# Routed experts of a mixture-of-experts layer in units of two blocks, with the weights as stationary operand

## The chip, the cores and the metric

The kernel runs on one core of one Trainium2 chip. The time is that of the whole program on the device, in microseconds (us), of the slowest core, here the only one. A core has five engines with queues of their own: TensorE (PE in the profile; PEld is its loading of stationary operands, PEq or PEldq its sequencer), VectorE (DVE), ScalarE (ACT), GpSimd (POOL) and SyncE (SP). They meet through semaphores. The matrix products run in f16 pairs: each f32 operand is split into a high and a low f16 part, and a product is three matmuls, high with high, high with low and low with high.

## The reference

16 sequences of 512 tokens of 256 channels, 8192 tokens in all. The first half is a causal attention of 16 heads on a layer-normed input, with a residual. The second half is the part that is changed, a shared expert and eight routed experts of inner width 512, of which each token takes its two best:

```python
def _swiglu(x, wg, wu, wd):
    return jax.nn.silu(x @ wg) * (x @ wu) @ wd
...
tk_probs, tk_idx = jax.lax.top_k(probs, TOP_K)
tk_probs = tk_probs / (jnp.sum(tk_probs, axis=-1, keepdims=True) + EPS)
onehot = tk_idx[..., None] == jnp.arange(NUM_EXPERTS)[None, None, :]
w = jnp.sum(tk_probs[..., None] * onehot.astype(tk_probs.dtype), axis=1)
out = _swiglu(xf, sWg, sWu, sWd)
for e in range(NUM_EXPERTS):
    out = out + w[:, e:e + 1] * _swiglu(xf, Wg[e], Wu[e], Wd[e])
```

## The kernel before

**Attention** comes first and is untouched. **The shared stage** follows: 64 blocks of 128 tokens pass the shared expert; beside them the routing is computed, the expert weights are split, and POOL scatters each token's number and weight into a table `tok_d` sorted by expert. The table is read back into `tok_rows`.

**The routed stage** handles the 16384 pairs of token and expert. Each expert's tokens fill blocks of 128, so that a block belongs to one expert. There are `BLOCKS` = 136 blocks, since the number that is needed depends on the data. With the reference's inputs the experts have 2049, 2274, 2171, 2365, 2119, 1642, 1520 and 2244 tokens, which fill 17, 18, 17, 19, 17, 13, 12 and 18 blocks: 131, and the last five are empty. Taken in twos of one expert they are 63 pairs and 5 single blocks.

For each block k, POOL gathers 128 rows of 512 f16 values (high and low) by an indirect DMA into one of four slots of `xrow` (`gather`, L764). PE transposes them (`transpose_rows`, L1776) into a PSUM bank, VectorE copies them to `xt` (`take_rows`, L1404). PE computes gate and up with the transposed rows as the stationary operand and the weights moving, 512 columns a matmul (`gate`, `up`; all their matmuls are recorded at L1516, in `products`). ScalarE takes the SiLU (L934), VectorE multiplies (`hidden`, L1418) into the f32 tile `hb`. PE transposes `hb` in four f32 transposes (`transpose_hidden`, L1801). ScalarE copies the high part (L941), VectorE the low part (L1409), both reading the transposed values from PSUM. PE multiplies with the down weights, 12 matmuls of 256 columns (`down`). ScalarE scales the result by the token's weight into `ysb` (`result`, L977), and POOL adds the 128 rows to the output by an indirect DMA with addition (`add`, L774 to L788).

**The order.** Every engine has its order written out in a `routed` function: PE does, in the body of block n, the hidden transposes of n-1, gate and up of n, the row transposes of n+1, down of n-1. POOL's order is `gather(k+3)`, then `add(k)`, for each k, and its instructions are unrolled. A gather waits until PE has transposed the block that was in its slot (`xT_in`). `add(k)` waits until `add(k-2)` has landed. When block k is the first of an expert, or lies past the last one used, it waits also for `add(k-1)`, because two blocks of different experts may hold the same token; that threshold is read from a table, `blk_wait` (L783). It waits for ScalarE's result (`y_out`) too. PE, VectorE and ScalarE run the blocks in a loop of four per turn. The address of an expert's weights is a register, loaded per block (L1871), and PE's sequencer works out an address (`ISA` in the order, FUSED_REGOPS in the trace) before most matmuls with `wbuf`.

Of the kernel before, what the change touches and what calls it, by code (L numbers as in the profile page):

```python
# [44 lines left out]
def build(nc, x, w_attn, b_attn, w_proj, b_proj, ln_scale, ln_bias, gate_w, Wg, Wu, Wd, sWg, sWu, sWd, rope, out):  # L45
# [18 lines left out]
    BLOCKS += BLOCKS % 2  # L64
    CC, HC = C // P, HID // P
# [17 lines left out]
    with ExitStack() as ctx:  # L83
# [98 lines left out]
        htl = sb("htl", [P, HC, P], F16)  # L182
        ysb = sb("ysb", [P, ROWS_AHEAD, C], F32)
# [34 lines left out]
        blk_cmp = sb("blk_cmp", [1, BLOCKS, E - 1], F32)  # L218
        blk_f = sb("blk_f", [1, BLOCKS], F32)
        blk_off = sb("blk_off", [1, BLOCKS], I32)  # L220
        blk_new = sb("blk_new", [1, BLOCKS, E - 1], F32)
        blk_first = sb("blk_first", [1, BLOCKS], F32)
        blk_turn = sb("blk_turn", [1, BLOCKS], F32)
        blk_wait = sb("blk_wait", [1, BLOCKS], I32)
# [3 lines left out]
        ps_r = bank[6:8]  # L228

# [386 lines left out]
        def _(pool):  # L616
# [157 lines left out]
            def add(k):  # L774
# [18 lines left out]
            for k in range(ROWS_AHEAD - 1):  # L793
                gather(k)
# [11 lines left out]
        def _(act):  # L806
# [173 lines left out]
            def routed(n, slot, turn, prev, nxt):  # L980
                if prev:
                    high(n - 1)
# [936 lines left out]
```

## Time and profile before

| | us |
|---|---|
| runs | 1857.8, 1861.85, 1862.31 |
| median | 1861.85 |
| the profiled execution's own time | 1864.24 |
| its span, first to last instruction | 1862.4 |
| PE busy (share of the span) | 1683.4 (90%) |
| PE loads busy | 1026.5 (55%) |
| VectorE busy | 1167.2 (63%) |
| ScalarE busy | 862.9 (46%) |
| POOL busy | 774.5 (42%) |

The span is what the profiler's views cover; the execution's own time is a little longer. A matmul's recorded length holds its way through the array, so that lengths overlap: what a group costs is the time from its first start to the next group's first start. Waits are given to whoever came last. "issue to landing" of a DMA runs from the start of its instruction on the issuing engine to the semaphore of its last packet.

### The profile page before, as it was taken

The page shows a single profiled execution, that of the slowest core. Times are in us where ns is not written, and L with a number is a line of the kernel's source. Part 1 is how long each engine was busy: PE and PEld are TensorE (multiplying, and loading weights), DVE is VectorE, ACT ScalarE, POOL GpSimd, SP SyncE. Part 2 cuts the span into 40 slices and gives each one's busy share as a digit, 9 for nine tenths or more (in the row PEclk, how much of TensorE's full clock was granted, in tenths as well). Part 3 has the DMA queues.
Part 4 walks back from the last instruction along what each step waited for, and adds up shares of the span by engine and source line. Part 5 has one row for each costly group of instructions (what it writes and reads, how often), then busy time and mean ns, then how long its engine had stood idle before and what let it go on. Part 6 is the DMA issues. An engine that isn't in the chain of part 4 may idle for free.

```text
span 1862.4 us, 44561 instructions
## 1 busy us (share of the span) xinstructions
PE 1683.4 (90%) x14225; PEld 1026.5 (55%) x14227; DVE 1167.2 (63%) x2091; ACT 862.9 (46%) x1257; POOL 774.5 (42%) x1003
## 2 busy tenths in 40 slices
PE   2689999999999999974998999989999999999997
PEld 2344554545454554432765666656666666666664
DVE  5568888888888888864467777843333333333332
ACT  1366666666666666652333224533333333333332
POOL 1123333333333333332102776335555555555554
PEclk9799999999999999995999999999999999999999
DMA  2322333333332332312535643323333333333332
GB/s 68 103 82 82 101 104 92 103 104 103 104 102 88 102 103 92 92 48 79 190 121 165 197 119 86 85 55 58 58 59 57 57 59 59 58 56 57 59 60 40
DMA packets 168686, 163.17 MB, mean 88 GB/s; under 512 B 29681, under 2 KB 159217, under 8 KB 168562
## 3 DMA queue, kind: packets, MB, share of 16 engines
q1 hardware_dynamic: 138354, 125.66, 22.0%
q0 software_dynamic: 30208, 35.81, 12.0%
q8 instruction: 83, 1.36, 0.3%
q14 instruction: 41, 0.34, 0.1%
HBM read 100.82 MB, written 60.30 MB: 87 GB/s over the span
## 4 chain that ended last, share of the span: by engine, by line
PE 69%; DVE 11%; issue 7%; DMA 5%; ACT 3%; SPq 3%; POOL 1%; DVEq 0%; ACTq 0%; POOLq 0%
PE pair_s L1516 25%; PE bank L1516 20%; PE bank L1650 4%; PE pair_t L1801 4%; PE pair_s L1576 3%; PE pair_t L1624 2%; PE pair_t L1776 2%; SPq L458 2%; DMA q_op<-m_row 2%; DMA out_x<-ysb,tok_rows 2%; ACT qkh L829 2%; PE bank L1666 1%; PE bank L1610 1%; DVE qkl L1028 1%; DVE xhl L1178 1%
## 5 line engine op out<-in xcount | busy, mean ns | idle before, releaser
L852 ACT ACTIVATE prob<-pair_t 128x1024 f32<-128x1024 f32 x320 | 327.6, 1024 | 262.4 <-PE pair_t L1624 258.1
L679 POOL TENSOR_SCALAR_AFFINE_SELECT prob<-prob 128x256 f32<-128x256 f32 (+1 forms) x448 | 197.8, 456 | 499.0 <-ACT prob L852 495.9
L1516 PE MATMUL pair_s<-wbuf,xt 128*128 x1632 | 374.4, 379 | 1.0 <-DVE xt L1404 1.0
L788 POOL DMA_INDIRECT out_x<-ysb,tok_rows x136 | 215.3, 1583 | 240.0 <-ACT ysb L977 195.9
L1409 DVE TENSOR_TENSOR htl<-pair_t,hth 128x512 f16<-128x512 f32 x200 | 138.0, 690 | 227.9 <-ACT hth L941 221.6
L1418 DVE SCALAR_TENSOR_TENSOR hb<-pair_s,h_s,sg 128x512 f32<-128x512 f32 x200 | 149.9, 749 | 199.0 <-PE pair_s L1516 197.9
L1516 PEld LDWEIGHTS pair_s<-wbuf,xt 128*128 128x128 f16 x1632 | 159.6, 98 | 163.1 <-issue 1.1
L977 ACT ACTIVATE ysb<-bank,row_w 128x256 f32<-128x256 f32 x136 | 64.5, 474 | 310.4 <-PE bank L1516 310.4
L934 ACT ACTIVATE sg<-pair_s,silu_s 128x512 f32<-128x512 f32 x200 | 137.4, 687 | 152.7 <-PE pair_s L1516 145.6
L750 POOL DMA_INDIRECT tok_d<-tok_w,dest_i x128 | 125.9, 983 | 159.6 <-DVE dest_i L1359 118.3
L1516 PE MATMUL bank<-wbuf,hth 128*128 x1088 | 185.7, 273 | 1.5 <-DVE htl L1409 1.5
L1650 PE MATMUL bank<-prob,v_op 128*32 128x512 f32 (+3 forms) x2048 | 182.5, 452 | 2.1 <-POOL prob L679 1.7
L1516 PE MATMUL pair_s<-wsh,xt 128*128 128x512 f16 x768 | 180.1, 383 | 0.0
L941 ACT CAST hth<-pair_t 128x512 f16<-128x512 f32 x200 | 116.4, 582 | 135.2 <-PE pair_t L1801 134.4
L1116 DVE TENSOR_REDUCE mx<-pair_s 128x2 f32<-128x1024 f32 x128 | 156.0, 1219 | 34.6 <-PE pair_s L1596 33.1
L769 POOL DMA_INDIRECT xrow<-xhl_d,tok_rows x136 | 133.9, 984 | 79.5 <-issue 40.5
L1576 PE MATMUL pair_s<-k_op,q_op 48*128 48x512 f16 (+3 forms) x1024 | 128.0, 308 | 42.2 <-DVE mx L1116 14.1
L1516 PE MATMUL bank<-wbuf,htl 128*128 x544 | 148.3, 273 | 0.0
L1624 PE MATMUL pair_t<-q_op,k_op 49*128 49x512 f16 (+3 forms) x1024 | 123.7, 299 | 19.1 <-DMA q_op<-m_row 17.0
L1119 DVE TENSOR_REDUCE mx<-pair_s 128x2 f32<-128x768 f32 x128 | 121.7, 951 | 16.1 <-PE pair_s L1596 15.1
L1576 PEld LDWEIGHTS pair_s<-k_op,q_op 48*128 48x128 f16 x1024 | 34.4, 94 | 163.3 <-DVE mx L1116 79.4
L1801 PE MATMUL pair_t<-ident,hb 128*128 128x128 f32 x800 | 120.9, 274 | 1.0 <-DVE hb L1418 1.0
(227 smaller groups left out, 2776.6 us busy)
## 6 DMA issues: line engine op xcount, KB each, us to landing
q_op<-qk_d SPq DMA_DIRECT2D x192, 64.0 KB, 2.4
k_op<-qk_d SPq DMA_DIRECT2D x192, 64.0 KB, 2.4
x_in<-in_L_attn_x SPq DMA_DIRECT2D x16, 512.0 KB, 4.4
qk_d<-qkh SPq DMA_DIRECT2D x32, 256.0 KB, 2.1
qk_d<-qkl SPq DMA_DIRECT2D x32, 256.0 KB, 2.3
xres<-in_L_attn_x SPq DMA_DIRECT2D x16, 512.0 KB, 4.4
x_d<-x SPq DMA_DIRECT2D x32, 256.0 KB, 2.1
xhl_d<-xhl SPq DMA_DIRECT2D x32, 256.0 KB, 2.4
```

The costliest lines, as they stand in the source:

```text
L679: last = nc.gpsimd.affine_select(out=v, in_=v, compare_op=ALU.is_ge, fill=0.0, base=0, pattern=[[0, v.shape[1]], [1, P]], channel_multipli ...
L788: pool.indirect_dma_start(out=out, out_offset=bass.IndirectOffsetOnAxis(ap=tok_rows[:, k, 0:1], axis=0), in_=ysb[:, k % ROWS_AHEAD], in_of ...
L852: nc.scalar.activation(prob[:, half, u].rearrange("p a n -> p (a n)"), pair_t[:].rearrange("p a n -> p (a n)"), ACT.Exp, scale=exp_by).the ...
L934: nc.scalar.activation(sg[:, par], ps_g[:], ACT.Silu, scale=silu_s[:, r:r + 1]).then_inc(S["sg_done"], 1)
L1116: last = nc.vector.tensor_reduce(dst[:, 3, 2 * u:2 * u + 2], pair_s[:], AX_X, ALU.max)
L1409: nc.vector.tensor_tensor(htl[:].rearrange("p c n -> p (c n)"), ps_h[:], hth[:].rearrange("p c n -> p (c n)"), ALU.subtract).then_inc(S["h ...
L1418: nc.vector.scalar_tensor_tensor(out=hb[:], in0=ps_u[:], scalar=h_s[:, r:r + 1], in1=sg[:, par], op0=ALU.mult, op1=ALU.mult).then_inc(S["h ...
L1516: last = nc.tensor.matmul(out, a, m, start=(i == 0), stop=(i == n - 1))
L1576: nc.tensor.matmul(ps_s[a][:, lo:lo + P * (q + 1)], q_op[64 * a:64 * a + KR, par, pair, P * q:P * (q + 1)], k_op[64 * a:64 * a + KR, par, ...
L1624: last = nc.tensor.matmul(ps_t[a][:, lo:lo + n], k_op[rows, par, pair, P * k:P * (k + 1)], q_op[rows, par, pair, P * k:], start=start, sto ...
L1650: last = nc.tensor.matmul(ps_o[32 * h:32 * h + 32, P * k:], v_op[:, vpar, k, GH * gg + h, :], pr[:, unit, h % 2, lo:lo + n], start=(piece ...
L1801: last = nc.tensor.transpose(ps_h[:, P * k:P * (k + 1)], hb[:, P * k:P * (k + 1)], ident[:])
```

## The change

Only the routed stage changes, and the part of the routing that numbers the blocks. The blocks are now taken in units: 64 double units (two blocks of one expert) and 8 single blocks behind them. Each expert's tokens fill double units first; a rest of one block or less goes to a single. The position of a token is computed for this (`count_blocks`, `rows_in_order`, `experts_of_units`), with a few operations more on VectorE.

In a unit the weights are the stationary operand and the transposed rows of both blocks move: 256 columns a matmul in a double unit, 128 in a single. The product comes out transposed, inner channels on the partitions, so the hidden values need no transposes on PE. A double unit has 48 gate and up matmuls, in two halves of the inner width with a PSUM bank each for gate and up, 8 row transposes and 24 down matmuls. The high part and the low part now read `hb2`, a tile in SBUF. PE's body of unit u is: gate and up of u, row transposes of u+1, down of u-1. VectorE copies the rows of a unit at once.

On POOL the gathers of four blocks come ahead of the stage. Then, for each two blocks k and k+1: `gather(k+4)`, `gather(k+5)`, `add(k)`, `add(k+1)`. For the single blocks (k of 128 and above) every add waits for the one before it. `xrow` and `ysb` keep four slots.

```diff
+    DBL = NTOK // P
+    SINGLE = BLOCKS - 2 * DBL
+    UNITS = DBL + SINGLE
+    assert SINGLE >= E and DBL % 2 == 0
...
+        xt2 = sb("xt2", [P, 2, 2 * CC, 2 * P], F16)
+        hb2 = sb("hb2", [P, 2, HID], F32)
+        hth2 = sb("hth2", [P, 2, HC, 2 * P], F16)
+        htl2 = sb("htl2", [P, 2, HC, 2 * P], F16)
...
-        def routed_blocks(engine, body):
-
-            for k in range(4):
-                body(N_SH + k, k, 0, k > 0, True)
-            with engine.Fori(1, BLOCKS // 4 - 1) as i:
-                for k in range(4):
-                    body(4 * i + (N_SH + k), k, i, True, True)
-            for k in range(4):
-                body(N_ALL - 4 + k, k, BLOCKS // 4 - 1, True, k < 3)
+        def unit_size(u):
+
+            return 0 if u < 0 or u >= UNITS else 2 if u < DBL else 1
+
+        def routed_units(engine, body):
+
+            for u in range(2):
+                body(u, 2 * u, 2 * u, 0, [unit_size(u + k) for k in (-1, 0, 1)])
+            with engine.Fori(1, DBL // 2 - 1) as i:
+                for k in range(2):
+                    body(2 * i + k, 4 * i + 2 * k, 2 * k, i, [2, 2, 2])
+            for u in range(DBL - 2, UNITS):
+                first = 2 * u if u < DBL else 2 * DBL + u - DBL
+                body(u, first, first % ROWS_AHEAD, first // ROWS_AHEAD, [unit_size(u + k) for k in (-1, 0, 1)])
...
-                    before = 16
-                    if k > ROWS_AHEAD:
+                    before = 16 * ((k - 1) // ROWS_AHEAD) + 16
+                    if ROWS_AHEAD < k < 2 * DBL:
                         before = pool.value_load(blk_wait[0:1, k - 1:k], min_val=16, max_val=16 * BLOCKS)
...
-            for k in range(ROWS_AHEAD - 1):
+            for k in range(ROWS_AHEAD):
                 gather(k)
 
             for par in range(2):
                 pool.wait_ge(y_stored[par], 16 * (TILES // 2))
-            for k in range(BLOCKS):
-                if k + ROWS_AHEAD - 1 < BLOCKS:
-                    gather(k + ROWS_AHEAD - 1)
-                add(k)
+            for k in range(0, BLOCKS, 2):
+                for t in range(k, k + 2):
+                    if t + ROWS_AHEAD < BLOCKS:
+                        gather(t + ROWS_AHEAD)
+                for t in range(k, k + 2):
+                    add(t)
...
+            def unit_silu(u, hh, w):
+
+                act.wait_ge(S["g_in"], 2 * u + (N_SH + hh + 1))
+                act.wait_ge(S["h_done"], 2 * u + (N_SH + hh - 1) if some(u) else N_SH)
+                nc.scalar.activation(sg[:, hh, 0:2 * w], ps_gate[hh][:, 0:2 * w], ACT.Silu, scale=silu_s[:, 0:1]
+                                     ).then_inc(S["sg_done"], 1)
+
+            def unit_high(u, par, hh, w, first_before):
+
+                act.wait_ge(S["h_done"], 2 * u + (N_SH + hh + 1))
+                if hh == 0 and some(first_before):
+                    act.wait_ge(S["yp_in"], first_before + N_SH)
+                nc.scalar.copy(hth2[:, par, 2 * hh:2 * hh + 2, 0:w],
+                               hb2[:, hh, 0:2 * w].rearrange("p (c n) -> p c n", c=2)).then_inc(S["hh_done"], 1)
+
+            def result(k, t, slot, turn):
+
+                act.wait_ge(S["yp_in"], k + (N_SH + 1))
                 if some(turn):
                     act.wait_ge(y_added[slot], 16 * turn)
+                nc.scalar.activation(ysb[:, slot], ps_down[t][:, 0:C], ACT.Copy,
+                                     scale=row_w[:, bass.ds(k, 1)]).then_inc(S["y_out"], 1)
+
+            def routed(u, first, slot, turn, sizes):
+                par, (before, n, _) = slot_parity(u, slot), sizes
+                for hh in range(2):
+                    unit_silu(u, hh, P * n)
+                    unit_high(u, par, hh, P * n, first - before)
+                for t in range(before):
+                    result(first - before + t, t, *slot_of(slot, turn, t - before))
...
+            def unit_rows(u, par, end, w):
+
+                dve.wait_ge(S["xT_in"], end + N_SH)
+                dve.wait_ge(S["u_in"], 2 * u + (N_SH - 2) if some(u) else N_SH)
+                nc.vector.tensor_copy(xt2[:, par, :, 0:w],
+                                      ps_x16[:, 0:2 * CC * w].rearrange("p (c n) -> p c n", c=2 * CC)
+                                      ).then_inc(S["xt_done"], 1)
+
+            def unit_hidden(u, hh, w):
+                dve.wait_ge(S["u_in"], 2 * u + (N_SH + hh + 1))
+                dve.wait_ge(S["sg_done"], 2 * u + (N_SH + hh + 1))
+                if some(u):
+                    dve.wait_ge(S["hh_done"], 2 * u + (N_SH + hh - 1))
+                nc.vector.scalar_tensor_tensor(out=hb2[:, hh, 0:2 * w], in0=ps_up[hh][:, 0:2 * w], scalar=h_s[:, 0:1],
+                                               in1=sg[:, hh, 0:2 * w], op0=ALU.mult, op1=ALU.mult
+                                               ).then_inc(S["h_done"], 1)
+
+            def unit_low(u, par, hh, w):
+                dve.wait_ge(S["hh_done"], 2 * u + (N_SH + hh + 1))
+                nc.vector.tensor_tensor(htl2[:, par, 2 * hh:2 * hh + 2, 0:w],
+                                        hb2[:, hh, 0:2 * w].rearrange("p (c n) -> p c n", c=2),
+                                        hth2[:, par, 2 * hh:2 * hh + 2, 0:w], ALU.subtract).then_inc(S["hl_done"], 1)
+
+            def routed(u, first, slot, turn, sizes):
+                par, (_, n, after) = slot_parity(u, slot), sizes
+                unit_hidden(u, 0, P * n)
+                unit_low(u, par, 0, P * n)
+                unit_hidden(u, 1, P * n)
+                if after:
+                    unit_rows(u + 1, 1 - par, first + (n + after), P * after)
+                unit_low(u, par, 1, P * n)
+
+            unit_rows(0, 0, 2, 2 * P)
+            routed_units(dve, routed)
...
+            def unit_rows(u, first, n, slot, turn):
+
+                for t in range(n):
+                    here, count = slot_of(slot, turn, t)
+                    pe.wait_ge(row_gathered[here], 16 * count + 16)
+                    if t == 0:
+                        pe.wait_ge(S["xt_done"], u + N_SH)
+                    for c in range(2 * CC):
+                        to = P * (n * c + t)
+                        last = nc.tensor.transpose(ps_x16[:, to:to + P], xrow[:, here, P * c:P * (c + 1)], ident_h[:])
+                    last.then_inc(S["xT_in"], 1)
+
+            def hidden_half(out, par, hh, w, begin, off):
+
+                for k in range(2):
+                    col = P * (2 * hh + k)
+                    i = 0
+                    for c in range(CC):
+                        high, low = (bass.ds(begin + (off + part * CC * HID + c * HID + col), P) for part in range(2))
+                        for a, x in ((high, c), (high, CC + c), (low, c)):
+                            last = nc.tensor.matmul(out[:, w * k:w * k + w], wbuf[:, a], xt2[:, par, x, 0:w],
+                                                    start=(i == 0), stop=(i == 3 * CC - 1))
+                            i += 1
+                return last
+
+            def unit_hidden(u, par, hh, w, begin):
+
+                if hh == 0:
+                    pe.wait_ge(S["xt_done"], u + (N_SH + 1))
+                pe.wait_ge(S["sg_done"], 2 * u + (N_SH + hh - 1) if some(u) else N_SH)
+                if hh == 1 and not some(u):
+                    pe.wait_ge(S["hl_done"], N_SH)
+                hidden_half(ps_gate[hh], par, hh, w, begin, WG).then_inc(S["g_in"], 1)
+                pe.wait_ge(S["h_done"], 2 * u + (N_SH + hh - 1) if some(u) else N_SH)
+                hidden_half(ps_up[hh], par, hh, w, begin, WU).then_inc(S["u_in"], 1)
+
+            def unit_down(u, par, n, free, begin):
+
+                pe.wait_ge(S["hl_done"], 2 * u + (N_SH + 2))
+                pe.wait_ge(S["y_out"], free + N_SH)
+                for t in range(n):
+                    products(ps_down[t][:, 0:C],
+                             [((hth2[:, par, k, P * t:P * (t + 1)], htl2[:, par, k, P * t:P * (t + 1)]),
+                               weights(begin, WD, k, C, HC * C)) for k in range(HC)]).then_inc(S["yp_in"], 1)
+
+            def routed(u, first, slot, turn, sizes):
+                par, (before, n, after) = slot_parity(u, slot), sizes
                 begin = at(offset[par])
+                for hh in range(2):
+                    unit_hidden(u, par, hh, P * n, begin)
+                if before:
                     pe.reg_mov(offset_down, offset[1 - par])
+                if after:
+                    pe.reg_load(offset[1 - par], unit_off[0:1, bass.ds(u + 1, 1)])
+                    unit_rows(u + 1, first + n, after, *slot_of(slot, turn, n))
+                if before:
+                    unit_down(u - 1, 1 - par, before, first - before, at(offset_down))
+
+            pe.reg_load(offset[0], unit_off[0:1, 0:1])
+            unit_rows(0, 0, 2, 0, 0)
+            routed_units(pe, routed)
+            unit_down(UNITS - 1, (UNITS - 1) % 2, 1, BLOCKS - 1, at(offset[(UNITS - 1) % 2]))
```

**POOL's order** in the middle of the routed stage, before: L769 is the gather into `xrow`, L788 the add to the output, L783 the read of the threshold; `added` and `y_out` are the semaphores of the landed adds and of ScalarE's results.

```order
L769 DMA xrow<-xhl_d,tok_rows 128x512 [waits xT_in]
L783 TENSOR_LOAD blk_wait [waits added1]
L783 ISA x2
L788 DMA out_x<-ysb,tok_rows 8320x256 [waits added2,y_out]
L769 DMA xrow<-xhl_d,tok_rows 128x512 [waits xT_in]
L783 TENSOR_LOAD blk_wait [waits added2]
L783 ISA x2
L788 DMA out_x<-ysb,tok_rows 8320x256 [waits added3,y_out]
```

And now, two blocks of the stage; L802 is the gather and L821 the add:

```order
L802 DMA xrow<-xhl_d,tok_rows 128x512 [waits xT_in] x2
L816 TENSOR_LOAD blk_wait [waits added0]
L816 ISA x2
L821 DMA out_x<-ysb,tok_rows 8320x256 [waits added1,y_out]
L816 TENSOR_LOAD blk_wait [waits added1]
L816 ISA x2
L821 DMA out_x<-ysb,tok_rows 8320x256 [waits added2,y_out]
```

Gather and add took turns; two gathers and two adds do now.

**PE's order** at the end of a body in the loop, before: the last up matmuls, the row transposes of the next block (L1776, `rowg1` is the gather's semaphore), the beginning of down of the block before.

```order
L1516 MATMUL pair_s<-wbuf,xt 128x512 x2
L1871 TENSOR_LOAD blk_off
L1776 MATMUL pair_t<-ident_h,xrow 128x128 [waits xt_done,rowg1]
L1776 MATMUL pair_t<-ident_h,xrow 128x128 x3
L1516 ISA [waits y_out,hl_done]
L1516 MATMUL bank4<-wbuf,hth 128x256
L1516 ISA
L1516 MATMUL bank4<-wbuf,hth 128x256
```

And now, in a double unit, from the load of the next unit's weight address (L2015) on; L1971 are the row transposes of the two blocks of the next unit, L1617 is down of the unit before:

```order
L2015 TENSOR_LOAD unit_off
L1966 ISA
L1971 MATMUL pair_t<-ident_h,xrow 128x128 [waits xt_done,rowg0]
L1971 MATMUL pair_t<-ident_h,xrow 128x128 x3
L1971 MATMUL pair_t<-ident_h,xrow 128x128 [waits rowg1]
L1971 MATMUL pair_t<-ident_h,xrow 128x128 x3
L1960 ISA
L2001 REGISTER_ALU [waits hl_done]
L1617 ISA [waits y_out]
L1617 MATMUL bank4<-wbuf,hth2 128x256
L1617 ISA
L1617 MATMUL bank4<-wbuf,hth2 128x256
```

The transposes wait for two gathers, one after the other, and down stands behind both.

## Rows read from the trace of the kernel before

**Rows 1.** Busy time by stretch: PE, PEld, DVE, ACT, POOL (x), clock, DMA, GB/s.

```profile
1300.00:1400.00 100.00, 100.00 (x704) 66.00 (x703) 39.00 (x66) 36.28 (x67) 56.43 (x44) 1.00 0.35 57
```

**Rows 2.** Timeline of one routed block: start, length, engine, line, tiles.

```profile
1500.38 2.75 PE L1516 MATMUL pair_s<-wbuf,xt 128*128 x12
...
1502.97 0.39 PE L1776 MATMUL pair_t<-ident_h,xrow 128*128 128x128 f16 x4
...
1503.17 0.75 DVE L1418 SCALAR_TENSOR_TENSOR hb<-pair_s,h_s,sg 128x512 f32<-128x512 f32 x1 [1.12 <-PE pair_s L1516]
1503.19 0.38 PE L1516 MATMUL bank<-wbuf,hth 128*128 x2
...
1503.45 0.98 POOL L769 DMA_INDIRECT xrow<-xhl_d,tok_rows  x1 [0.30 <-issue]
...
1503.84 0.41 DVE L1404 COPY xt<-pair_t 128x512 f16<-128x512 f16 x1
...
1504.39 0.27 PE L1516 MATMUL bank<-wbuf,htl 128*128 x1
...
1504.50 0.60 PE L1801 MATMUL pair_t<-ident,hb 128*128 128x128 f32 x4
...
1504.89 0.47 ACT L977 ACTIVATE ysb<-bank,row_w 128x256 f32<-128x256 f32 x1 [2.33 <-PE bank L1516]
1504.94 1.67 PE L1516 MATMUL pair_s<-wbuf,xt 128*128 x7
...
1506.21 1.58 POOL L788 DMA_INDIRECT out_x<-ysb,tok_rows  x1 [1.77 <-ACT ysb L977]
```

**Rows 3.** Waits of PE in the routed stage: total us, times, longest.

```profile
PE pair_t L1776 <- DMA xrow<-xhl_d,tok_rows: 0.6, 1, 0.6
```

**Rows 4.** One add group (L788), 1300 to 1800: issue to landing.

```profile
DMA to landing us min/median/max: 3.6/3.8/3.9
```

**Rows 5.** One gather group (L769), 1300 to 1800: issue to landing.

```profile
DMA to landing us min/median/max: 2.7/2.8/3.0
```

**Rows 6.** Chain of waits, 1250 to 1258.5: start, us, what.

```profile
1252.33 4.16 DMA xrow<-xhl_d,tok_rows
1256.49 0.05 issue
1256.54 0.40 PE pair_t L1776 x4
```

**Rows 7.** POOL and DVE timeline where the routed stage begins.

```profile
1220.51 1.00 POOL L769 DMA_INDIRECT xrow<-xhl_d,tok_rows  x1 [34.34 <-DMA tok_rows<-tok_d]
...
1221.26 1.27 DVE L1458 SCALAR_TENSOR_TENSOR wbuf<-wbuf,wsc 128x1024 f16<-128x1024 f32 x1
...
1221.82 1.54 POOL L769 DMA_INDIRECT xrow<-xhl_d,tok_rows  x1 [0.31 <-issue]
...
1223.66 0.95 POOL L769 DMA_INDIRECT xrow<-xhl_d,tok_rows  x1 [0.30 <-issue]
```

**Rows 8.** Address operations of PE's sequencer beside one down product (L1516).

```profile
L1516 PEldq FUSED_REGOPS  x8: 46/46/46, 1502.1 to 1503.0; - x8
```

**Rows 9.** POOL timeline at the end.

```profile
1848.70 1.55 POOL L788 DMA_INDIRECT out_x<-ysb,tok_rows  x1 [3.08 <-DMA out_x<-ysb,tok_rows]
1853.25 1.55 POOL L788 DMA_INDIRECT out_x<-ysb,tok_rows  x1 [3.00 <-DMA out_x<-ysb,tok_rows]
```

**Rows 10.** Windows around the entry to the routed stage; columns as rows 1.

```profile
1215.00:1225.00 10.00, 7.42 (x56) 5.00 (x53) 7.05 (x11) 3.63 (x5) 3.48 (x3) 1.00 0.28 80
1225.00:1235.00 10.00, 8.14 (x53) 5.08 (x54) 3.58 (x8) 2.30 (x4) 0.94 (x1) 1.00 0.14 41
```

**Rows 11.** Last down product and first hidden product of the routed stage, PE.

```profile
1225.86 0.82 PE L1516 MATMUL pair_s<-wbuf,xt 128*128 x3 [0.96 <-DVE xt L1404]
...
1849.68 0.27 PE L1516 MATMUL bank<-wbuf,htl 128*128 x1
```

**Rows 12.** Groups of DVE, 985 to 1015: busy us, mean ns, idle before.

```profile
L1348 DVE TENSOR_TENSOR lg<-lg,nblk 128x512 f32<-128x512 f32 x1 | 0.7, 692 | 0.0
```

More of the change, by code:

```diff
@@ L217, in build @@
         row_w = sb("row_w", [P, BLOCKS], F32)
[L218 to L224, printed above, removed]
+        unit_cmp = sb("unit_cmp", [1, UNITS, E - 1], F32)
+        unit_f = sb("unit_f", [1, UNITS], F32)
+        unit_off = sb("unit_off", [1, UNITS], I32)
+        one_cmp = sb("one_cmp", [1, SINGLE, E - 1], F32)
+        one_f = sb("one_f", [1, 3, SINGLE], F32)
+        spilt = sb("spilt", [1, 1], F32)
+        dbl_new = sb("dbl_new", [1, DBL, E - 1], F32)
+        dbl_first = sb("dbl_first", [1, DBL], F32)
+        blk_f = sb("blk_f", [1, DBL, 2], F32)
+        blk_turn = sb("blk_turn", [1, 2 * DBL], F32)
+        blk_wait = sb("blk_wait", [1, 2 * DBL], I32)
         ps_g, ps_u, ps_h, ps_x, ps_z, ps_l = bank[0], bank[1], bank[2], bank[3], bank[4], bank[5]
@@ L228, in build @@
         ps_r = bank[6:8]
+        ps_gate, ps_up, ps_down = (bank[0], bank[2]), (bank[1], bank[5]), (bank[4], bank[6])
         names = ("k_filled const_in w_in x_in0 x_in1 res_in ops0 ops1 qks0 qks1 "
@@ L975, in result @@
                 if some(turn):
                     act.wait_ge(y_added[slot], 16 * turn)
-                nc.scalar.activation(ysb[:, slot], ps_z[:, 0:C], ACT.Copy, scale=row_w[:, bass.ds(n - N_SH, 1)]
-                                     ).then_inc(S["y_out"], 1)
-            def routed(n, slot, turn, prev, nxt):
-                if prev:
-                    high(n - 1)
-                silu(n, slot % 2, 0)
-                if prev:
-                    result(n - 1, (slot - 1) % ROWS_AHEAD, turn if slot else turn - 1)
@@ L987, in _ @@
-            routed_blocks(act, routed)
-            high(N_ALL - 1)
-            result(N_ALL - 1, (BLOCKS - 1) % ROWS_AHEAD, BLOCKS // ROWS_AHEAD - 1)
+                nc.scalar.activation(ysb[:, slot], ps_down[t][:, 0:C], ACT.Copy,
[7 more added lines that the diff above has]
+                    result(first - before + t, t, *slot_of(slot, turn, t - before))
@@ L991, in _ @@
+            routed_units(act, routed)
+            last = 2 * DBL + SINGLE - 1
+            result(last, 0, last % ROWS_AHEAD, last // ROWS_AHEAD)
         @block.vector
@@ L1347, in rows_in_order @@
                 step(V.tensor_tensor(lg[:], lg[:], ranks, ALU.add))
-                step(V.tensor_tensor(lg[:], lg[:], per_expert(nblk[:, 3]), ALU.add))
+                step(V.tensor_tensor(tmp[:], lg[:], per_expert(nblk[:, 8]), ALU.is_ge))
+                V.tensor_tensor(lg[:], lg[:], per_expert(nblk[:, 7]), ALU.add)
+                step(V.tensor_tensor(tmp[:], tmp[:], per_expert(nblk[:, 9]), ALU.mult))
+                step(V.tensor_tensor(lg[:], lg[:], tmp[:], ALU.add))
             def place():
@@ L1483, in _ @@
                                     ).then_inc(S["row_w_done"], 1)
-            def routed(n, slot, turn, prev, nxt):
-                if prev:
-                    low(n - 1)
-                hidden(n, slot % 2, 0)
-                if nxt:
-                    take_rows(n + 1, 1 - slot % 2)
-            take_rows(N_SH, 0)
-            routed_blocks(dve, routed)
-            low(N_ALL - 1)
+            def unit_rows(u, par, end, w):
[27 more added lines that the diff above has]
+            routed_units(dve, routed)
         @block.tensor
@@ L1859, in at @@
                 return pe.snap(register, min_val=0, max_val=(E - 1) * SLOT)
-            def routed(n, slot, turn, prev, nxt):
-                par = slot % 2
-                if prev:
-                    transpose_hidden(n - 1)
+            def unit_rows(u, first, n, slot, turn):
[8 more added lines that the diff above has]
+                    last.then_inc(S["xT_in"], 1)
@@ L1874, in routed @@
-                if prev:
-                    down(n - 1, at(offset_down))
-            pe.reg_load(offset[0], blk_off[0:1, 0:1])
-            transpose_rows(N_SH, 0, row_gathered, 0)
-            routed_blocks(pe, routed)
-            transpose_hidden(N_ALL - 1)
-            down(N_ALL - 1, at(offset[(N_ALL - 1) % 2]))
+                if after:
+                    pe.reg_load(offset[1 - par], unit_off[0:1, bass.ds(u + 1, 1)])
+                    unit_rows(u + 1, first + n, after, *slot_of(slot, turn, n))
```

91 lines of the change are left out of this document (58 added, 33 removed).

## The prediction

> **What bounds the kernel now.** I read the busy time by stretch first. In the routed stage the reader is to see TensorE (PE) busy in all 100 us of 100, at a granted clock of 1.00, with VectorE at 39, ScalarE at 36 and GpSimd (POOL) at 56 [rows 1]. The waits agree: between 1236 and 1845 us PE waits once, for 0.6 us, on a gather of rows [rows 3]. Next the timeline of one block gives the price of each part, from the start of one group of matmuls to the start of the next [rows 2]. The 12 gate and up matmuls of 512 columns take 1502.97 - 1500.38 = 2.59 us, the four f16 row transposes 0.22, the 12 down matmuls of 256 columns 1504.50 - 1503.19 = 1.31 (0.109 each), the four f32 transposes of the hidden values 1504.94 - 1504.50 = 0.44. A block costs 4.56 us and two blocks 9.12; 136 blocks cost 620 us.
>
> **PE's work after the change.** The f32 transposes go: 0.88 us per two blocks. The 24 matmuls of 512 columns become 48 of 256, at 0.109 each 5.23 us instead of 5.18. Rows (0.44) and down (24 x 0.109 = 2.62) stay. A unit of two costs 8.29 us. PE's sequencer has more to do: 12 pairs of loads and matmuls need 8 address operations now, and 1.5 times as many groups come. Eight such operations, spanning some 10.5 pairs, start between 1502.1 and 1503.0 [rows 8]: 0.086 us per pair, below the 0.109 of 256 columns. So double units are not bound there. In the eight single blocks the hidden matmuls have 128 columns; transposes of that width pass at 0.055 us [rows 2], so the sequencer's 0.086 decides, between 48 x 0.055 = 2.6 and 48 x 0.086 = 4.1 us. I take 4.1, the nearest row with address operations.
> The Trainium skill ("TensorE: Matmul & The Clock Gate", section "Back-to-back issue gap") gives about 81 ns as the sustained pace of load and matmul pairs at 128 columns. No row of 128 columns here is that slow, the transposes pass at 55; by its figure the estimate for a single's hidden part would be 3.9 us, by the transposes' row 2.6.
>
> **VectorE and ScalarE.** Their counts per unit of two stay (two SiLUs, two hidden products, two high and two low parts, two results); the row copy doubles in width, from 0.41 us [rows 2] to at most 0.82. After the last up matmul VectorE needs the hidden product (0.75 us) [rows 2] and that copy, 1.6 us, while PE has rows and down, 3.06 us. They stay hidden. Routing gets about three more operations on 512 values at 0.7 us [rows 12]; the scatter and its load have slack, so I charge 1 us, between 0 and 3.
>
> **The loop that the change closes.** This is the step that decides. POOL now issues, per unit m, the two gathers of unit m+2 and then the two adds of unit m. Since POOL goes in order, the gathers of unit m+2 stand behind the adds of unit m-1. On PE, down of unit m-1 stands at the end of body m; the transposes of unit m+2 come in body m+1, behind only the hidden part of unit m+1, 5.23 us later. Before, gather k+3 stood behind add k-1, and between down k-1 and the transposes of block k+3 lay a whole body and a hidden part, 4.56 + 3.03 = 7.6 us, against one add and one gather.
> I count from the moment when PE has finished down of unit m-1 (1504.50 in the timeline). The result of a block starts on ScalarE at +0.39 and ends at +0.86 (1505.36); an add begins 0.85 us after that (1506.21) [rows 2]. The unit's first block is 1.31 us earlier, so its add runs from +0.40 to +1.99. POOL leaves 0.30 between two instructions [rows 2, 7], so the second add runs from +2.29 to +3.88, the first gather from +4.18 to +5.16, the second from +5.46. The adds land 3.8 us after their start [rows 4], at +6.1 the later, so the next unit's adds and results never wait for them. A gather lands 2.8 us after its start [rows 5]: +8.26. PE takes up a late row block after 0.05 us and then needs 0.40 for four transposes instead of 0.22 [rows 6]. Then down of unit m, 2.62 us, ends at 8.26 + 0.05 + 0.40 + 2.62 = +11.3 us. That is the period, since the next turn starts from there. PE's own 8.29 us are 3 us shorter, and its 0.83 us of savings are paid out as waiting.
> The low end: were the first add free, the second starts at +1.71 and the period is 10.7. The high end: early gathers landed after 4.16 us [rows 6], which gives 12.7. One thing speaks for more than 11.3. The second of the first gathers took 1.54 us instead of about 0.97, beside a VectorE operation with two SBUF inputs (1221.26 to 1222.53) [rows 7]. The low parts, one per half, read PSUM and SBUF before and read two SBUF tensors now; the first half's falls near +4.3 to +5.0, on the gathers. I take half of that stretch, 0.3, and a period of 11.6 us.
> The Trainium skill ("SBUF — State Buffer", section "Who interferes with whom") says that a VectorE instruction with two SBUF inputs contends with a GpSimd instruction that reads SBUF. The one stretched gather agrees. By the rule in full the period would be 11.9, by undisturbed gathers 11.3.
>
> **The sum, against the profiled execution** (1864.24 us, span 1862.4; the median shown is 2.4 lower). Today the first hidden part starts at 1225.86 [rows 11]. It will need two gathers: 1221.82 + 4.16 [rows 6, 7], transposes and the wide copy put it at 1227. Hidden, transposes, product and copy (uncovered, as no down stands there) and the next hidden part, transposes and down bring the end of down 0 to about 1242.5. The next two units add strictly one after the other: the second add starts up to 4.6 us after the first (1853.25 - 1848.70) [rows 9], 2.7 more than above, so two periods of 14.3: 1271. Then 59 periods of 11.6 = 684: 1955. The next waits for one gather only, 10: 1965. The last double's down behind a single's hidden part, 6.9: 1972. Seven bodies of singles at 4.1 + 0.2 + 1.0 + about 0.5 of loads and waits = 5.8: 2013. The last down: 2014.5. Today from the last down (1849.68 + 0.27) [rows 11] to the add 3.3 us pass and from the add to the end 9.15 [rows 9]; the adds will not lag there, so 1.7 + 9.15: 2025. With 1 us of routing, 1.8 around the span and 2.4 off for the median: **2025 us**, 163 slower.
>
> **Rivals.** (1) PE stays the bound and the change pays: 64 x 0.83 = 53 us saved, 8 x 1.2 lost on singles, 1 us of routing: about 1820. For it: PE is the only engine that is full [rows 1], POOL's instructions sum to 2 x (1.59 + 0.98 + 0.60) = 6.3 us per unit, under 8.29. Against: the sum of POOL is not the question but where the gathers stand. It decides only if down m-1 to the landing takes under 5.23 us, and the add, two gathers and a landing alone are 1.71 + 1.59 + 0.30 + 0.98 + 0.30 + 2.8 = 7.7.
> (2) A shorter loop: the first add is out of the way and the gathers are undisturbed. 61 periods of 10.7: 61 x 0.9 = 55 less, 1970.
> (3) The loop plus a lower clock: PE is idle some 3 us of 11.6, in two pieces. At half clock down takes 2.62 more and the hidden part 5.23 more, which would no longer fit the wait: 16.6 per unit, 2330 at worst; for a tenth of the stage 2055. Against it: with gaps up to 1.9 us and PE busy in 7.42 and 8.14 of 10 us the granted clock stayed at 1.00, the 2.4 GHz level [rows 10].
> (4) Landings like the early ones throughout, 12.7: 2095.
>
> **How the numbers follow.** Main case 0.70, between 1995 and 2055 for a period of 11.3 to 12.0 and singles between 4.5 and 6.5. Rival 1 0.07, rival 2 0.10, rival 3 0.07, rival 4 0.06. I set the range to 1975 to 2070, which leaves out rivals 1 and 4 and most of 3. The measurement tells 0.3% (some 6 us) from no change. Faster by more: 0.06. Within: 0.01. Slower: 0.93.
>
> **What would show it.** In the profile after: PE's row transposes wait on the gather's DMA about 60 times for some 3 us each; the period of a unit is 11 to 12 us; PE is busy about 75% there at clock 1.00; POOL shows add, add, gather, gather without longer gaps, then idles for ScalarE's result. The forecast is wrong if PE stays above 95% busy in the double units (rival 1), or if the wait of the transposes names another engine. If the wait is under 2.5 us, an add or a landing was mis-sized. In the singles, matmuls 0.08 apart would show the sequencer, 0.055 would not.

## The result, and the profile after

| | before | after |
|---|---|---|
| median, us (lowest to highest, 8 runs each) | 1862.53 (1857.8 to 1867.9) | 2057.61 (2050.58 to 2061.17) |
| profiled execution, its span, mean granted clock | 1864.24, 1862.4, 0.974 | 2052.94, 2051.2, 0.951 |

The ratio is 1.1037, 95% interval 1.1017 to 1.1057: slower by about 195 us, where 163 were forecast. The time lies inside the range of 1975 to 2070, and just above the 1995 to 2055 of its main case.

Two windows of the profile after, on the routed stage; the columns are those of [rows 1].

```profile
1300.00:1400.00 100.00, 79.35 (x678) 65.08 (x676) 30.81 (x45) 29.50 (x51) 44.49 (x35) 0.95 0.28 46
1500.00:1600.00 100.00, 81.01 (x680) 66.27 (x677) 29.30 (x42) 29.58 (x51) 45.52 (x35) 0.93 0.28 45
```

Where [rows 1] has PE busy in 100 of 100 us at clock 1.00, some 80 are left, and at a clock of 0.95 and 0.93. The waits of PE between 1236 and 2040 us in the profile after (total us, times, longest) name almost one thing only, the transfer of [rows 3]:

```profile
PE pair_t L1971 <- DMA xrow<-xhl_d,tok_rows: 151.0, 123, 4.4
PE pair_t L1971 <- issue: 2.9, 7, 0.6
PE bank L1617 <- ACT ysb L1027: 0.8, 1, 0.8
```

POOL's timeline after, two turns of the loop (start, length, line, tiles, idle before and its releaser; L821 is an add, L802 a gather):

```profile
1499.31 1.63 POOL L821 DMA_INDIRECT out_x<-ysb,tok_rows  x1 [5.25 <-ACT ysb L1027]
1501.24 1.59 POOL L821 DMA_INDIRECT out_x<-ysb,tok_rows  x1 [0.30 <-issue]
1503.14 1.01 POOL L802 DMA_INDIRECT xrow<-xhl_d,tok_rows  x1 [0.31 <-DMA out_x<-ysb,tok_rows]
1504.45 0.98 POOL L802 DMA_INDIRECT xrow<-xhl_d,tok_rows  x1 [0.30 <-issue]
1510.59 1.63 POOL L821 DMA_INDIRECT out_x<-ysb,tok_rows  x1 [5.16 <-ACT ysb L1027]
1512.52 1.59 POOL L821 DMA_INDIRECT out_x<-ysb,tok_rows  x1 [0.30 <-issue]
1514.42 1.00 POOL L802 DMA_INDIRECT xrow<-xhl_d,tok_rows  x1 [0.30 <-DMA out_x<-ysb,tok_rows]
1515.73 0.98 POOL L802 DMA_INDIRECT xrow<-xhl_d,tok_rows  x1 [0.31 <-issue]
1523.40 1.63 POOL L821 DMA_INDIRECT out_x<-ysb,tok_rows  x1 [6.69 <-issue]
```

The order is add, add, gather, gather, and then POOL idles. The first turn takes 1510.59 - 1499.31 = 11.28 us, the second 1523.40 - 1510.59 = 12.81, with the same instructions. These two are near the ends of what occurs: of the 59 turns in the loop 12 take under 11.4 us and 16 over 12.2; the median is 11.86. The chain of waits shows the difference in one place (start, us, what):

```profile
1499.31 3.78 DMA out_x<-ysb,tok_rows
...
1503.14 0.40 POOL xrow L802
...
1504.45 2.77 DMA xrow<-xhl_d,tok_rows
1507.22 0.05 issue
1507.27 0.40 PE pair_t L1971 x4
1507.66 1.42 PE bank L1617 x12
...
1509.27 0.48 ACT ysb L1027
...
1515.73 2.79 DMA xrow<-xhl_d,tok_rows
...
1518.56 0.43 PE pair_t L1971 x4
1518.99 4.31 PE bank L1617 x24
```

This is the loop of the prediction, piece by piece: add, gather, landing, transposes, down, result, add. (Where the chain has the first add's transfer, the second add stands on POOL in the same time.) In the second turn the 24 down matmuls last 4.31 us instead of 24 x 0.109 = 2.62. PE's timeline and two windows show why:

```profile
1517.21 0.40 PE L1971 MATMUL pair_t<-ident_h,xrow 128*128 128x128 f16 x4 [1.59 <-DMA xrow<-xhl_d,tok_rows]
1518.56 0.43 PE L1971 MATMUL pair_t<-ident_h,xrow 128*128 128x128 f16 x4 [0.96 <-DMA xrow<-xhl_d,tok_rows]
...
1519.50 0.64 PE L1617 MATMUL bank<-wbuf,hth 128*128 x2
1519.92 0.42 PE L1617 MATMUL bank<-wbuf,htl 128*128 x1
1520.14 0.64 PE L1617 MATMUL bank<-wbuf,hth 128*128 x2
...
1522.46 0.38 PE L1617 MATMUL bank<-wbuf,hth 128*128 x2
1522.68 0.27 PE L1617 MATMUL bank<-wbuf,htl 128*128 x1
1522.79 0.38 PE L1617 MATMUL bank<-wbuf,hth 128*128 x2
```

```profile
1516.00:1518.50 2.50, 0.40 (x4) 0.23 (x4) 0.49 (x1) 0.62 (x1) 0.71 (x1) 1.00 0.36 105
1518.60:1522.00 3.40, 3.40 (x19) 2.46 (x20) 1.29 (x2) 0.15 (x1) 0.00 (x0) 0.53 0.00 0
1522.40:1525.00 2.60, 2.60 (x27) 2.32 (x25) 0.00 (x0) 0.76 (x2) 1.60 (x1) 1.00 0.00 0
```

After two gaps of 1.59 and 0.96 us the granted clock falls to its lower level (0.53 in the window, against the 0.50 that 1.2 GHz would be). Three matmuls start over 0.64 us (1519.50 to 1520.14), where at 2.4 GHz they do so over 0.33 (1522.46 to 1522.79). Some 14 matmuls at 0.10 us more make the 1.5 us. PE works behind its two waits there, on the path that closes the loop, so every such stretch lengthens the turn.

### The profile page after: what moved, and what is told of

Same layout as the page of the kernel before. It is cut to its first block, busy times and chain, and to the rows that moved or that the text cites. A ratio compares the mean times of both kernels' runs of the same rounds, so it can differ in the third digit from the quotient of the medians.

```text
span 2051.2 us, 47286 instructions
## 1 busy us (share of the span) xinstructions
PE 1717.0 (84%) x15505; PEld 1153.3 (56%) x15507; DVE 1168.6 (57%) x2062; ACT 875.1 (43%) x1273; POOL 785.2 (38%) x1005
## 4 chain that ended last, share of the span: by engine, by line
PE 43%; DMA 18%; issue 14%; DVE 10%; ACT 5%; POOL 4%; SPq 3%; POOLq 2%; ACTq 0%; DVEq 0%
PE bank L1617 17%; DMA xrow<-xhl_d,tok_rows 9%; PE pair_s L1617 6%; DMA out_x<-ysb,tok_rows 6%; PE bank L1751 4%; PE pair_s L1677 3%; POOL out_x L821 2%; SPq L487 2%; PE pair_t L1725 2%; POOLq L816 2%; DMA q_op<-m_row 2%; ACT ysb L1027 1%; ACT qkh L864 1%; PE pair_t L1971 1%; DMA k_op<-qk_d 1%
## 5 line engine op out<-in xcount | busy, mean ns | idle before, releaser
L821 POOL DMA_INDIRECT out_x<-ysb,tok_rows x136 | 218.6, 1608 | 422.1 <-ACT ysb L1027 364.6
L1575 DVE SCALAR_TENSOR_TENSOR hb<-pair_s,h_s,sg 128x512 f32<-128x512 f32 (+1 forms) x72 | 51.9, 721 | 328.2 <-PE pair_s L1982 328.2
L1617 PE MATMUL bank<-wbuf,hth 128*128 x1088 | 233.3, 318 | 1.0 <-ACT ysb L1027 0.8
L1982 PE MATMUL pair_s<-xt,wbuf 128*128 128x256 f16 (+1 forms) x1728 | 194.2, 267 | 2.0 <-DVE xt L1566 1.9
L783 POOL DMA_INDIRECT tok_d<-tok_w,dest_i x128 | 127.3, 995 | 161.9 <-DVE dest_i L1426 120.7
L1971 PE MATMUL pair_t<-ident_h,xrow 128*128 128x128 f16 x544 | 54.7, 225 | 154.1 <-DMA xrow<-xhl_d,tok_rows 151.3
L1617 PE MATMUL pair_s<-wsh,xt 128*128 128x512 f16 x768 | 179.7, 382 | 0.0
L1982 PEld LDWEIGHTS pair_s<-xt,wbuf 128*128 x1728 | 163.6, 98 | 23.0 <-issue 2.6
L1617 PE MATMUL bank<-wbuf,htl 128*128 x544 | 172.2, 317 | 0.0
L1019 ACT CAST hth<-hb 128x512 f16<-128x512 f32 (+1 forms) x144 | 85.5, 594 | 196.8 <-DVE hb L1575 196.8
L802 POOL DMA_INDIRECT xrow<-xhl_d,tok_rows x136 | 139.4, 1025 | 72.6 <-issue 34.1
L1617 PEld LDWEIGHTS bank<-wbuf,hth 128*128 128x128 f16 x1088 | 122.7, 113 | 37.5 <-issue 1.7
L1566 DVE COPY xt<-pair_t 128x1024 f16<-128x1024 f16 (+1 forms) x72 | 47.6, 662 | 157.9 <-PE pair_t L1971 157.9
L1971 PEld LDWEIGHTS pair_t<-ident_h,xrow 128*128 128x128 f16 x544 | 31.6, 98 | 182.9 <-DMA xrow<-xhl_d,tok_rows 179.2
L1170 DVE TENSOR_REDUCE mx<-pair_s 128x2 f32<-128x768 f32 x128 | 121.7, 951 | 16.2 <-PE pair_s L1697 15.1
```

Of the source, the lines that this page charges most:

```text
L783: pool.indirect_dma_start(out=tok_d, out_offset=bass.IndirectOffsetOnAxis(ap=dest_i[:, t, k:k + 1], axis=0), in_=tok_w[:, t, k, :], in_off ...
L802: pool.indirect_dma_start(out=xrow[:, k % ROWS_AHEAD], out_offset=None, in_=xhl_d, in_offset=bass.IndirectOffsetOnAxis(ap=tok_rows[:, k, 0 ...
L821: pool.indirect_dma_start(out=out, out_offset=bass.IndirectOffsetOnAxis(ap=tok_rows[:, k, 0:1], axis=0), in_=ysb[:, k % ROWS_AHEAD], in_of ...
L1170: nc.vector.tensor_reduce(dst[:, 2, c:c + 2], pair_s[:, :, 0:384], AX_X, ALU.max)
L1617: last = nc.tensor.matmul(out, a, m, start=(i == 0), stop=(i == n - 1))
L1982: last = nc.tensor.matmul(out[:, w * k:w * k + w], wbuf[:, a], xt2[:, par, x, 0:w], start=(i == 0), stop=(i == 3 * CC - 1))
```

## The experiments

The theory to test: POOL's order closes a loop from down m-1 over two adds, two gathers and a landing to down m (11.3 us), and the lower clock inside it makes 11.9. Rivals: POOL's load or the contention for SBUF; the paired order as such; the row transposes' place ahead of down; PE's own work.

**1. Gathers one unit earlier.** Ahead of the adds of unit m, POOL issues the gathers of unit m+3 instead of those of m+2. Two more gathers are issued before the loop.

```diff
+            for t in range(ROWS_AHEAD, ROWS_AHEAD + 2):
+                gather(t)
             for k in range(0, BLOCKS, 2):
-                for t in range(k, k + 2):
+                for t in range(k + 2, k + 4):
                     if t + ROWS_AHEAD < BLOCKS:
                         gather(t + ROWS_AHEAD)
```

> The kernel after, with only the order of POOL changed: the gathers of unit m+3 (not m+2) stand before the adds of unit m, still in four slots. Theory (the loop down of m-1, two adds, two gathers, row transposes, down of m sets the period): the landing gets a whole body more, 13.5 us against the 8.3 it needs, so the loop no longer binds and PE does, 8.3 us per double unit, PE over 97% busy there at clock 1.00. 60 periods of 8.3 instead of 11.94 are 218 us less, the first two units some 10 less: 2057 - 230 = about 1828 us. Rival (the smaller matmuls or the waits of VectorE and ScalarE cost the time, the order of POOL does not matter): unchanged within 10 us, about 2055. Rival (the landing of a gather is slow by itself, from contention): waits on the gather stay over 1 us each, about 1930.

Measured: 1824.17 us (4 runs), ratio to before 0.9767 (0.9727 to 0.9808). A window of the routed stage, and POOL's timeline of one turn:

```profile
1500.00:1600.00 100.00, 100.00 (x966) 90.18 (x964) 42.12 (x62) 41.81 (x73) 62.50 (x49) 1.00 0.38 62
```

```profile
1502.42 1.63 POOL L821 DMA_INDIRECT out_x<-ysb,tok_rows  x1 [2.17 <-ACT ysb L1029]
1504.35 1.59 POOL L821 DMA_INDIRECT out_x<-ysb,tok_rows  x1 [0.30 <-issue]
1506.24 1.01 POOL L802 DMA_INDIRECT xrow<-xhl_d,tok_rows  x1 [0.30 <-issue]
1507.55 0.98 POOL L802 DMA_INDIRECT xrow<-xhl_d,tok_rows  x1 [0.30 <-issue]
1510.74 1.63 POOL L821 DMA_INDIRECT out_x<-ysb,tok_rows  x1 [2.20 <-ACT ysb L1029]
```

On POOL the row looks the same, but each gather brings a unit that is needed one turn later. PE does not wait between 1300 and 1750 us, the clock is 1.00, and a unit takes 1510.74 - 1502.42 = 8.32 us. PE's price of 8.29 in the prediction was right, and with PE's new body as it is, the whole loss comes with POOL's order. This version is faster than both kernels, than before by 2.3% (1.9 to 2.7).

**2. Gathers between the adds.** As 1, with the order add, gather, gather, add.

```diff
+                add(k)
                 for t in range(k + 2, k + 4):
                     if t + ROWS_AHEAD < BLOCKS:
                         gather(t + ROWS_AHEAD)
-                for t in range(k, k + 2):
-                    add(t)
+                add(k + 1)
```

> The kernel after, with POOL's order per two blocks: first add, two gathers, second add. The gathers stay those of unit m+2. This is a dose of the loop: the second add (1.59 + 0.30 us) leaves it. Theory: gathers start at +2.29 and +3.59, the second lands at +6.4, period 6.4 + 0.05 + 0.40 + 2.62 = 9.5 us against 11.3 without the clock's part, and with a shorter idle time the clock stays at 1.00; 59 x (11.94 - 9.5) = 144 us less, about 1913 us. Rival (the order of POOL does not matter): about 2055. Rival (it is the second gather behind the first, not the adds, that counts): no shorter loop, above 2030.

Measured: 1890.50 us, ratio 1.0128 (1.0092 to 1.0165). The median turn is 9.35 us. Between 1300 and 1750 us PE waits 48 times, 36.5 us in all and at most 0.9 at once, at full clock:

```profile
1500.00:1600.00 100.00, 91.52 (x853) 79.26 (x852) 38.10 (x55) 36.88 (x64) 56.95 (x44) 1.00 0.35 58
```

With the second add out of the loop the turn is 1.9 us shorter than the undisturbed one of after, as the theory says. The total was 23 us under the expectation: about 0.1 per unit, and the strictly ordered adds at the start, which do not lengthen the turn here (from hidden part to hidden part on PE the two turns take 9.24 and 9.47 us; in after 15.4 and 16.2). Some 4 us of it are not traced.

**3. Filler before the row transposes.** In each double unit 12 needless matmuls, 1.3 us of work inside a wait.

```diff
+                if n == 2:
+                    for _ in range(12):
+                        nc.tensor.matmul(bank[7][:, 0:2 * P], wsh[:, 0:P], wsh[:, P:3 * P], start=True, stop=True)
                 if before:
                     pe.reg_mov(offset_down, offset[1 - par])
```

> The kernel after, with 12 needless matmuls of 256 columns (1.3 us, operands in the shared weights, output to a bank that nobody reads) in each double unit between the hidden part and the row transposes, where PE waits some 1.7 us anyway. Theory (periods above 11.3 us come from the lowered clock, and the clock falls because PE idles): the filler costs nothing in its place and the clock stays at 1.00, all periods are 11.3: 59 x 0.64 = 38 us less, about 2020 us. Rival (the longer periods come from the loop itself, such as late landings, and the clock is a side matter): the time stays within 8 us of 2057. Rival (the filler delays the transposes): 2057 or more, up to 2130.

Measured: 2027.92 us, ratio to before 1.0863 (1.0824 to 1.0902), so some 30 us faster than after, with more work on PE:

```profile
1300.00:1400.00 100.00, 89.10 (x816) 76.05 (x814) 30.58 (x44) 31.14 (x54) 46.88 (x36) 1.00 0.29 47
1500.00:1600.00 100.00, 87.97 (x792) 74.49 (x790) 30.60 (x44) 29.86 (x52) 44.76 (x35) 0.98 0.28 46
```

PE's waits between 1300 and 1750 us fall from 90.2 to 50.4 us, both 76 times. The median turn is 11.31 us, the loop at full clock; three of the turns are over 12.2. With more work and a higher clock (0.99 over the stage instead of 0.93) the kernel is faster, which shows the clock as the missing term for these 30 us. The 59 turns still take 11.44 us on average; what the rest of the 38 us would need was not tested.

**4. Before with the paired order.** The kernel before, with POOL's gathers and adds in twos.

```diff
-            for k in range(BLOCKS):
-                if k + ROWS_AHEAD - 1 < BLOCKS:
-                    gather(k + ROWS_AHEAD - 1)
-                add(k)
+            for k in range(0, BLOCKS, 2):
+                for t in range(k, k + 2):
+                    if t + ROWS_AHEAD < BLOCKS:
+                        gather(t + ROWS_AHEAD)
+                for t in range(k, k + 2):
+                    add(t)
```

> The kernel before (blocks one by one, all of PE's order as it was), with only POOL's order of the change: four gathers ahead, then gather k+4, gather k+5, add k, add k+1. Theory: the order alone is harmless, since from down of block k-1 to the transposes of block k+4 PE has two bodies and a hidden part, 12 us, against 8.3 needed. Period 4.56 per block, PE over 99% busy: 1862 us, within 5. Rival (two gathers and two adds in a row are slow in themselves, whatever PE's bodies are): above 1900.

Measured: 1865.78 us (10 runs), ratio 1.0001 (0.9978 to 1.0024); PE is busy in 100 of 100 us. The pairing alone costs nothing while PE takes the blocks one by one. The loop closes only with PE's body of the change: a unit needs two landed gathers, and down stands behind both.

**5. Constant addresses in the singles.** Version 1, where the single blocks take expert 0's weights at fixed addresses in the gate and up matmuls (so their rows get the wrong expert's inner layer).

```diff
-                        high, low = (bass.ds(begin + (off + part * CC * HID + c * HID + col), P) for part in range(2))
+                        high, low = ((bass.ds if some(begin) else lambda s, w: slice(s, s + w))(
+                            begin + (off + part * CC * HID + c * HID + col), P) for part in range(2))
...
-                    unit_hidden(u, par, hh, P * n, begin)
+                    unit_hidden(u, par, hh, P * n, begin if n == 2 else 0)
```

> The kernel of the first experiment (gathers one unit earlier), and in the eight single blocks the gate and up matmuls take expert 0's weights at constant addresses, so that their 32 address operations per block go; the single blocks are computed with the wrong expert's weights. Theory (singles are bound by PE's sequencer, 0.086 us per matmul of 128 columns): their matmuls then pass at about 0.055 us, the hidden part takes 2.7 us instead of 4.1 and a body 4.6 to 4.9 us instead of 6.3; 8 x 1.5 = 12 us less at most, some of it given back as the strictly ordered adds (4.7 us each) become the bound of the singles: 1824 - 10 = about 1814 us. Rival (the array itself needs 0.085 us for a pair of 128 columns when the stationary operand changes each time, as a sustained pace): no change, 1824, and the matmuls still 0.085 apart.

Measured: 1823.92 us, ratio 0.9761 (0.9727 to 0.9794). First PE's timeline of single bodies in after, the first of the eight and a later one, then in this version (the cost of a group is read from its start to the next):

```profile
1987.16 1.50 PE L1982 MATMUL pair_s<-xt,wbuf 128*128 128x128 f16 x24
1988.50 0.83 PE L1982 MATMUL pair_t<-xt,wbuf 128*128 128x128 f16 x12
...
2017.85 2.15 PE L1982 MATMUL pair_s<-xt,wbuf 128*128 128x128 f16 x24
2019.90 1.14 PE L1982 MATMUL pair_t<-xt,wbuf 128*128 128x128 f16 x12
...
2024.07 2.17 PE L1982 MATMUL pair_s<-xt,wbuf 128*128 128x128 f16 x24
```

```profile
1776.03 1.50 PE L1985 MATMUL pair_s<-xt,wbuf 128*128 128x128 f16 x24
1777.37 0.83 PE L1985 MATMUL pair_t<-xt,wbuf 128*128 128x128 f16 x12
...
1780.24 1.50 PE L1985 MATMUL pair_s<-xt,wbuf 128*128 128x128 f16 x24
```

24 matmuls take 2.05 us with computed addresses (at 2017.85) and 1.34 without: 0.085 and 0.056 each. The sequencer bounds six of the eight singles, as forecast. The first two pass at 0.056 even in after (1.34 us at 1987.16): there the address operations began some 1.4 us ahead of the first matmul, at 1985.7 and 1992.1, where the later bodies have 0.1 to 0.2 us; the 32 operations last from 4.0 to 4.2 us in all of them.

The body falls to 4.21 us, where the expectation had 4.6 to 4.9. The medians of this version and of version 1 are 0.3 us apart, with runs that scatter over 9 and 13 us; in the profiled executions the time from the first add to the last is 564.8 us against 569.5, so 4.7 us are gained in place of 10. POOL's timeline shows where the rest went:

```profile
1803.17 1.55 POOL L821 DMA_INDIRECT out_x<-ysb,tok_rows  x1 [3.11 <-DMA out_x<-ysb,tok_rows]
1807.78 1.55 POOL L821 DMA_INDIRECT out_x<-ysb,tok_rows  x1 [3.06 <-DMA out_x<-ysb,tok_rows]
1812.32 1.55 POOL L821 DMA_INDIRECT out_x<-ysb,tok_rows  x1 [2.99 <-DMA out_x<-ysb,tok_rows]
```

The adds of the singles wait for one another, some 4.6 us each against 4.21 of PE, and end last: the last add starts at 1812.32, the last hidden part at 1792.88. The expectation named this bound and priced it too low.

**6. Down before the row transposes.** After, with PE's body as hidden u, down u-1, rows u+1.

```diff
+                if before:
+                    unit_down(u - 1, 1 - par, before, first - before, at(offset_down))
                 if after:
                     pe.reg_load(offset[1 - par], unit_off[0:1, bass.ds(u + 1, 1)])
                     unit_rows(u + 1, first + n, after, *slot_of(slot, turn, n))
-                if before:
-                    unit_down(u - 1, 1 - par, before, first - before, at(offset_down))
```

> The kernel after with POOL's order as it is, and only PE's body changed: hidden part of u, down of u-1, row transposes of u+1. Down of unit m then no longer stands behind the gathers of unit m+2. Theory: the gathers have hidden part, down, rows and copy to land, about 9.4 us against the 8.3 they need, so the waits on the gather go or shrink below 0.5 us; what is late next is VectorE's copy of the rows, now uncovered: per unit 5.23 + 2.62 + 0.44 + about 1.1 (0.35 of handing over, 0.7 of copy) = 9.4 us, 60 x (11.94 - 9.4) = 150 us less, about 1905 us. Rival (the wait for the gather is a matter of POOL and the DMA alone, wherever PE's down stands): about 2057 or more, since the uncovered copy comes on top.

Measured: 1914.26 us, ratio 1.0256 (1.0231 to 1.0281). POOL's order is as in after, and PE's wait between 1300 and 1750 us has another name:

```profile
PE pair_s L1982 <- DVE xt L1566: 50.3, 47, 1.1
```

Down no longer waits for the gathers, so the loop is open; the copy of the rows, which down had covered, now stands bare (1.1 us a unit), and the turn is 9.54 us (9.4 expected, and a total of 1905). Without touching POOL 143 us come back, which rules out POOL's load as the cause.

## Why the prediction was right, and its terms

The loop was named and priced before the run, and it is what sets the time. Its size was less exact than the total suggests. The terms, against the profiled execution after:

- **PE's work**, 8.29 us per unit: 8.32 in version 1. The waits would be late row gathers: they are, but for 3.7 us. In place of "some 60 times for 3 us" the two blocks of a unit wait apart, 123 times, 151 us in all. That is 2.5 per unit, at the edge of the prediction's sign for a mis-sized add or landing. Neither was: recorded lengths cover the beginning of each gap, and a turn less PE's work, 11.28 - 8.29, is 3.0. PE was busy 79 to 81%, not 75, and at a clock of 0.93 to 0.95, not 1.00: that sign failed.
- **The loop**, 11.3 us from [rows 2, 4 to 7]: 11.28 where undisturbed. The late transposes, charged with their recorded 0.40 us, cost 0.30 from start to start (1507.27 to 1507.57). From 1272.97 to 1977.72 the 59 turns take 704.75 us, 11.94 each, 0.66 over the undisturbed one, 39 us in all. The prediction had 0.3 for this, and for another cause.
- **The gathers** were charged with 0.3 us per turn and cost about 0.06. The stretching does occur: 20 of the 118 gathers of these turns took 1.04 to 1.49 us instead of 0.98 to 1.01, and each began while a low part (two SBUF inputs) was already running on VectorE. Where the gather began first it took 1.01 at most, so most turns pay next to nothing:

```profile
1466.23 0.69 DVE L1581 TENSOR_TENSOR htl<-hb,hth 128x512 f16<-128x512 f32 x1 [0.77 <-ACT hth L1019]
1466.31 1.49 POOL L802 DMA_INDIRECT xrow<-xhl_d,tok_rows  x1 [0.30 <-DMA out_x<-ysb,tok_rows]
...
1503.14 1.01 POOL L802 DMA_INDIRECT xrow<-xhl_d,tok_rows  x1 [0.31 <-DMA out_x<-ysb,tok_rows]
1503.25 0.69 DVE L1581 TENSOR_TENSOR htl<-hb,hth 128x512 f16<-128x512 f32 x1 [0.68 <-ACT hth L1019]
```

The Trainium skill ("SBUF — State Buffer", section "Who interferes with whom"), cited in the prediction, names this contention, and the stretched gathers agree with it. Its rule in full would have made the period 11.9; that 11.94 was measured does not confirm it, since the gathers make only 0.06 of the 0.66.
- **The clock** was charged at nothing in the main case, with 0.07 for rival 3, because it had held through the gaps of [rows 10]. This is the step that failed. The other 0.6 us per turn lie between the second group of transposes and the second add. In 29 of the 59 turns down has matmuls there at the lower level's pace; in the other 30 the way from those transposes to the first add is 3.36 us on average, 3.32 in the undisturbed turn. Experiment 3 gave back 30 of the 39 us. Rival 3 had 5 us per turn at worst and 0.5 for a tenth of the stage, 2055 us in all: it came about near that lower price, on top of the main case's loop.
- **The start**: the first hidden part began at 1226.59 (forecast 1227, and 1 us of routing on top), the first add at 1242.07 (1242.9, and the same 1 us). The two strict turns took 15.6 and 15.3 us (14.3 each), 2.3 us more in all.
- **Singles**: a body takes 2024.07 - 2017.85 = 6.22 us instead of 5.8. The sequencer's pace was right (0.085; 0.086 forecast); the loads and waits around it were too small by 0.4, some 3 us in all. "The adds will not lag there" was wrong for the last one, which starts 4.6 us after the one before it (2037.58 and 2042.17), waiting for its landing.
- **The wide copy** takes 0.69 us (at most 0.82 forecast) and stays covered.

The sum: with the 1 us of routing the prediction has the first add at 1243.9 in the span, 28.6 us for the two strict turns, 684.4 for the loop and 69.5 from there to the end, 2026.4 in all. Measured are 1242.07, 30.9, 704.75 and 73.48, in all 2051.2.

Some luck is in the small miss: the 0.3 us for gathers, 18 us in all, stood in for about half of the clock's cost. Without it the forecast would have been about 2007, 50 us short, though the range would still have held the time.

## What to carry to other kernels

When work is batched, count where a prefetch stands in its queue, not only how full that queue is. POOL had 6.3 us of work in a unit of 8.3 and still set the time, since each gather stood behind adds that waited for the down product that waited for that gather. One unit more of distance, a few lines, turned a loss of 10% into a gain of 2.3%. And TensorE, once it began to wait in the loop, also ran slower behind the wait: price that clock as a term of the sum.

## What the hardware showed unexpectedly

**Granted clock.** In after, with two gaps of about 1.6 and 0.9 us in a turn, it dropped to the 1.2 GHz level for some 3 us in 29 of 59 turns, and was 0.93 over the loop (1273 to 1978 us). With the gaps shortened by needless matmuls to 0.7 us on average (50.4 us in 76 waits) it was 0.99 there, and with the waits of experiment 2 (36.5 us in 48) and experiment 6 (50.3 us in 47, one per unit) it was 1.00. In after one turn at full clock and the next at the lower one stand side by side, with the same work and nearly the same gaps (1.68 and 0.88 us, then 1.59 and 0.96); what decides between them is open.

**Who comes first.** A gather that started 0.08 us after a low part on VectorE took 1.49 us, one that started 0.39 us after it 1.16, and one that started before it 1.01 at most. The stretch over 0.98 is some 0.1 us less than what was left of the low part's 0.69 (0.51 of 0.61, 0.18 of 0.30). So which of the two begins first, by less than 0.1 us, is worth 0.5 us on POOL. In the loop of version 1 two gathers took over 1.03 us, in that of after 20.
